# A pass of layer norm rows over two engines: where VectorE adds the finished rows

### What is the reference?

```python
h = jnp.maximum(_layernorm(x, axis=-1), 0.0)
x = x + _L3_gnn_ref(h, src, dst)

def _L3_gnn_ref(feat, src, dst):            # K = 10
    ...
    h = feat
    out = w[0] * feat
    for step in range(K):
        m = (h * src_norm[:, None])[src]
        h = jax.ops.segment_sum(m, dst, num_segments=n)
        h = h * dst_norm[:, None]
        out = out + w[step + 1] * h
    return out
```

### What was edited?

On DVE the add moves from behind the scales to between the moments and the scales, and it is the add of the chunk two back instead of one back. The first two chunks run ahead of the loop, and the last two adds behind it.

```diff
             def rows_of_e(c, s, before=None):
 
                 spread_of(xcols(c), CH)
+                if before is not None:
+                    add_rows(before, s)
                 scales_of(c, s)
-                if before is not None:
-                    add_rows(before, 1 - s)
 
             fresh()
-            rows_of_e(0, 0)
-            with dve.Fori(0, NCH // 2 - 1) as i:
+            for s in (0, 1):
+                rows_of_e(s, s)
+            with dve.Fori(1, NCH // 2) as i:
                 fresh()
-                rows_of_e(2 * i + 1, 1, 2 * i)
-                rows_of_e(2 * i + 2, 0, 2 * i + 1)
-            rows_of_e(NCH - 1, 1, NCH - 2)
-            add_rows(NCH - 1, 1)
+                for s in (0, 1):
+                    rows_of_e(2 * i + s, s, 2 * i + (s - 2))
+            for s in (0, 1):
+                add_rows(NCH - 2 + s, s)
```

### Where does the old version spend its time?

The page is one execution under the profiler, slowest core; times in us unless marked ns, Lnnn a source line. Parts: engine busy times, 40 slices in busy tenths (PEclk is TensorE's granted clock), DMA queues, the critical chain, the costliest instruction groups (busy, mean ns, idle before and its releaser), DMA issues.

```text
span 8895.2 us, 64216 instructions
## 1 busy us (share of the span) xinstructions
PE 1683.2 (19%) x7784; PEld 1228.7 (14%) x7784; DVE 5429.6 (61%) x18685; ACT 822.5 (9%) x2015; POOL 5699.5 (64%) x5754
## 2 busy tenths in 40 slices
PE   5744214210255405520022101000000000000000
PEld 1233203210144304410022101000000000000000
DVE  6687427658788744357778788655554564444520
ACT  0011101100022161100000000000004100000000
POOL 5767767645766647757677573566640576777777
PEclk8755555555555555555555555555555555555555
DMA  7044213210254523653434313143322122433310
GB/s 245 2 99 98 59 20 97 59 31 5 67 128 124 109 91 98 217 156 93 136 103 111 73 46 75 47 42 44 41 30 66 44 59 46 40 43 43 34 26 19
DMA packets 1197881, 660.28 MB, mean 74 GB/s; under 512 B 1057323, under 2 KB 1070560, under 8 KB 1195204
## 3 DMA queue, kind: packets, MB, share of 16 engines
q10 hardware_dynamic: 880608, 373.78, 15.4%
q0 software_dynamic: 174720, 155.54, 11.9%
q1 hardware_dynamic: 142436, 129.95, 4.9%
HBM read 236.69 MB, written 425.58 MB: 74 GB/s over the span
## 4 chain that ended last, share of the span: by engine, by line
POOL 35%; DVE 30%; issue 20%; DMA 8%; ACT 3%; POOLq 1%; PE 1%; DVEq 1%; ACTq 1%; SPq 0%
POOL G L574 15%; POOL look L574 7%; DVE G L2130 5%; POOL pair L574 4%; POOL seatmap L578 4%; POOL out L578 3%; DVE st L1596 3%; ACT wide_block L1143 2%; DVE G L2120 1%; DMA G<-tab,idxs 1%; DVE xm L1613 1%; DVE wide_block L1617 1%; POOL wide_block L574 1%; PE TR L1297 1%; DVE xm L1626 1%
## 5 line engine op out<-in xcount | busy, mean ns | idle before, releaser
L574 POOL DMA_INDIRECT G<-tab,idxs x1260 | 1319.3, 1047 | 452.3 <-issue 357.0
L574 POOL DMA_INDIRECT look<-flagtab,idxs x588 | 625.1, 1063 | 206.2 <-issue 170.0
L574 POOL DMA_INDIRECT X<-in_x,dst_gat x392 | 422.7, 1078 | 196.5 <-issue 124.2
L574 POOL DMA_INDIRECT G<-alt_e,idxs x420 | 439.7, 1047 | 150.4 <-issue 120.2
L1287 PE MATMUL TR<-w4T,shared 128*128 128x64 f32 x2356 | 492.0, 404 | 156.1 <-ACT shared L1007 156.1
L1287 PEld LDWEIGHTS TR<-w4T,shared 128*128 128x128 f32 x2356 | 478.6, 314 | 248.9 <-issue 248.9
L574 POOL DMA_INDIRECT pair<-lookup,idxs x392 | 410.8, 1048 | 140.0 <-issue 116.0
L578 POOL DMA_INDIRECT seatmap<-vals,idxs x392 | 409.6, 1045 | 140.7 <-issue 116.5
L574 POOL DMA_INDIRECT G<-alt_d,idxs x392 | 403.8, 1030 | 138.8 <-issue 115.0
L1596 DVE BATCH_NORM_STATS2 st<-xin 128x6 f32<-128x64 f32 x3136 | 419.2, 211 | 97.1 <-issue 47.5
L1304 PE MATMUL HP<-ident,tcar 128*64 128x128 f32 (+1 forms) x21 | 8.6, 410 | 2422.3 <-DVEq L1521 2411.6
(11 more groups left out here) (528 smaller groups left out, 7617.5 us busy)
## 6 DMA issues: line engine op xcount, KB each, us to landing
tab<-wide_block ACTq DMA_DIRECT2D x294, 448.0 KB, 3.8
tab<-rowsB ACTq DMA_DIRECT2D x98, 448.0 KB, 4.1
xin<-tab SPq DMA_DIRECT2D x84, 448.0 KB
raw<-G ACTq DMA_DIRECT2D x84, 448.0 KB
xin<-in_x SPq DMA_DIRECT2D x56, 448.0 KB, 5.0
tab<-wide_block ACTq DMA_DIRECT2D x2, 12544.0 KB, 55.1
out<-shared ACTq DMA_DIRECT2D x56, 448.0 KB, 5.8
staged<-wide_block SPq DMA_DIRECT2D x20, 1120.0 KB, 5.6
```

What stands on the lines that cost most here:

```text
L574: pool.indirect_dma_start(to, None, table, bass.IndirectOffsetOnAxis(ap=index, axis=0), bounds_check=bound, oob_is_err=False).then_inc(s, 16)
```

### What were the times without the change?

| | us |
|---|---|
| median of 3 runs | 8901.41 |
| lowest and highest | 8898.13, 8901.96 |
| profiled execution | 8896.84 |
| its span | 8895.2 |

### Faster or slower?

| | before, us | after, us |
|---|---|---|
| median | 8901.68 (4 runs) | 8806.35 (4 runs) |
| lowest and highest | 8898.13, 8905.93 | 8801.93, 8807.32 |
| profiled execution, its span | 8896.84, 8895.2 | 8807.17, 8805.5 |

The account below looks back on a forecast made before the run. No engine bounds the whole program; in the pass into the last layer ACT and DVE take turns. Overlap 94.4 plus entry 0.3 makes 94.7 us off 8901.41: 8806.7 us, range 8797 to 8822.

Parts of the forecast that it names:

- The reading of before: Pass into the last layer, 253.74 us: ACT busy 138.28, DVE 109.64, taking turns; ACT's root waited 134.4 us for DVE.
- Item 1: DVE's wait moves behind the moments, which then run beside ACT's rows: pass falls from 253.74 to 159.37, gain 94.4 us.
- Item 2: Add ahead of the scales delays them 0.4 us at most, hidden by DVE's slack before the root: cost 0.
- Rival A: Add not covered, DVE becomes the bound: up to 34 us given back, 8841; 9% together with milder forms of other rivals.
- Items 3 and 6: DVE's work queued behind the wait comes in ACT's order; at the pass's end the last adds overlap as before: 0.
- Item 4: ACT's stores land before their buffer half is wanted again; only chunk 0 is close: 0 to 1 us, taken as 0.
- Item 5: Pass entry: chunk 1's moments stand ahead of the loop, saving the step across the branch: 0 to 0.4, taken as 0.3.
- Item 7: ACT and DVE now always overlap in the pass; neither slows the other, 0 to 0.5 us, taken as 0.
- The rival by which two could hide only 2 us a chunk: By the skill's rates ACT works 2.1 us a chunk, so the pass gains only 54 us, some 8847; under 1%.
- C: DVE waits for the wrong count, chunk c-1, so the circle stays closed; 8901 at worst; 3% shared with D in full.
- D: Last layer behind the pass gives the gain back, 0 to 95 us, 8901 at the far end; 3% shared with C.
- a store that takes 16 us to land: Store not landed when its buffer half is wanted in the pass: 29 us over 13 pairs, 8930; hard form 3%.

Follow-up runs that it names:

- the last kernel: Changed kernel with SP, not ACT, issuing the stores of the pass into the last layer, and the add left out: 8789.19 us, pass 137.7 us.

### Why was the prediction right?

- **The reading of before.** Two engines in a circle, and busy times that add up to the stretch. The runs bear it out: the busy times stay, the stretch shrinks. The 134.4 us were not all of the same stretch, as the prediction has it: 114.9 of them lie in the pass. With the 0.5 before the last rows that is all the time that ACT was idle in it, 253.74 - 138.28 = 115.5, so the reading stands.
- **Item 1, the size.** I took the pass "a" as a pattern, 159.37 us. Measured 158.02. The root's idle time in one phase is 0.84 us here and 0.94 in the pass "a", 13 x 0.1 = 1.3 us; why, no run shows. With the entry's 0.4 the stage gave 96.1 us, 1.4 more than forecast.
- **Item 2, the cover.** The result was right, 0 us, as the kernel without the add shows. The size of the cover was wrong. "In the worst phase the sum leaves 0.9", I said, and took the time from the end of the moments to the root. But DVE has to reach the add in time as well, and it idles 0.55 to 0.58 and 0.89 to 0.91 us there, of which 0.37 is its own step. The rest is 0.2 and 0.5 us, 0.7 a pair. The reciprocal, too, starts later than reckoned, 1.46 us behind the end of ACT's rows in both phases, so the add puts the scales off by 0.2 and 0.5 us and not by 0.4 at most. Rival A was much nearer than its chance says.
- **Items 3 and 6**, as forecast: the last add at 1.15 us beside the store's flight, and POOL released by DVE as before.
- **Item 4, the stores.** 0, as taken: no wait of ACT for a DMA in the pass. Chunk 0's store was issued at 6695.56 and took 4.9 us, and its half was wanted at 6702.06, 1.6 us after it had landed. Issued 2 us late, as by SP, it is waited for.
- **Item 5, the entry.** 0.3 forecast. From the first moments to the first scaled row it is 6.72 us after and 7.10 before: 0.4.
- **Item 7, both at once.** The add takes 1.15 us and ACT's 14 rows 4.73 to 4.75 throughout, now with full overlap: neither slows the other. ACT's busy time rose by the 0.5 us of the pass "a", 138.28 to 138.75, because its rows start 0.23 us behind the root's start and not 0.21, so that less of the root runs beside them.
- **The rival by which two could hide only 2 us a chunk** fell as said: fourteen rows took 4.74 us, 0.339 each, in every run, and 95.7 us were hidden where it allowed 54.
- **Rivals C and D.** C fell with the result. The kernel with the add of one chunk back is the case described under C, and there my working was wrong: I thought that even with the wrong chunk the moments would overlap, and that the time could at most stay. It is slower than before by 21.6 us. Worked out, it would have been the rival on the slow side, and a nearer one than a store that takes 16 us to land. D fell, though its sign, a stretch of over 1956 us behind the pass, was set too close to before's 1955.6 to tell anything: the profile has 1956.8, and two later ones of the same kernel 1956.1 and 1954.5. A gain given back would show there as tens of us.
- **The runs' spread** was larger than the 6 us that I took it to be. The changed kernel's median was 8806.35, 8812.62 and 8804.56 on three occasions, with before at 8901.68, 8907.01 and 8898.23.

### What carries over to other kernels?

When two engines hand a chunk back and forth, add up their busy times over the stretch: if the sum is the stretch, they take turns, and the gain to be had is at most the smaller of the two (here 109.6, of which 95.7 came). Then list, for the engine that waits, what in its order stands behind the wait and is needed by the other for its next chunk; that has to move ahead, and it is the next chunk that counts, as the kernel with the add of one chunk back shows. Afterwards measure the slack of the engine that is not the bound from its own chain, its small steps included: here it was half of what the idle time promised.

### What did the runs show of the hardware?

- An instruction of DVE that stands behind a signal to ACT, a register step and a wait that is already fulfilled starts 0.36 to 0.37 us after the end of the one before (the kernels with one more add and with SP's stores).
- A store issued by ACT between two groups of its rows costs more than its 0.34 us: without it and the wait ahead of it, the distance from one chunk's rows to the next falls from 5.59 and 5.81 us to 4.83, in the last kernel, where DVE is not in the way.
- Fourteen rows of 128x64, with scale and bias from a tile, take ACT 4.73 to 4.75 us, 0.339 each, beside DVE's work or not. The Trainium skill (Vector Engine (DVE) Microarchitecture Reference, 5.2 Measured stream behaviour on trn2) says that ACT and DVE on disjoint tiles each keep their full rate; here the two share the tile X, in different columns of it, and the trace agrees, with 4.74 and 1.15 us before and after.
